# Starting the first expert's early blocks one attention step sooner, from eight tiles of routing

**Trace summary.** How to read it: one execution, slowest core, us unless ns; L and a number is a source line. 1 busy time by engine, 2 the same in 40 slices (tenths; PEclk the granted TensorE clock), 3 DMA queues, 4 the chain that set the end, 5 groups by cost and what they waited for, 6 DMA issues and landing times.

```text
span 587.7 us, 13275 instructions
## 1 busy us (share of the span) xinstructions
PE 523.3 (89%) x3198; PEld 450.5 (77%) x3199; DVE 345.3 (59%) x882; ACT 281.3 (48%) x699; POOL 283.1 (48%) x371
## 2 busy tenths in 40 slices
PE   2578888999999588999999997999999999999990
PEld 1456776887878467788888886788888888988880
DVE  1844888888888366756464357646435534346430
ACT  1167888787878333344443255235335323244320
POOL 4231225556463537467475346756644654336221
PEclk9789999999999669999999999999999999999996
DMA  7891000100001202026313654271262221531101
GB/s 226 235 409 59 20 19 19 37 19 27 27 27 29 35 21 54 11 37 191 81 28 47 187 171 125 73 203 20 40 193 62 36 45 26 145 106 29 25 11 25
DMA packets 29544, 46.67 MB, mean 79 GB/s; under 512 B 10150, under 2 KB 25024, under 8 KB 29248
## 3 DMA queue, kind: packets, MB, share of 16 engines
q1 hardware_dynamic: 17888, 35.78, 18.6%
q0 software_dynamic: 8960, 9.51, 10.2%
q10 hardware_dynamic: 2656, 0.91, 0.7%
HBM read 34.58 MB, written 11.61 MB: 79 GB/s over the span
## 4 chain that ended last, share of the span: by engine, by line
PE 64%; ACT 13%; DVE 6%; DMA 5%; issue 4%; POOL 1%; SPq 0%; ACTq 0%; POOLq 0%; DVEq 0%
PE psum L1383 15%; PE psum L1384 14%; PE psum L1385 14%; ACT p_sb L745 9%; PE psum L1298 6%; DMA w_raw<-in_experts 4%; PE psum L1432 4%; PE psum L1246 4%; PE psum L1241 2%; ACT uT L734 1%; PE psum L1445 1%; ACT qT L710 1%; PE psum L1262 1%; PE psum L1253 1%; ACT rows L739 1%
## 5 line engine op out<-in xcount | busy, mean ns | idle before, releaser
L1383 PE MATMUL psum<-w_hi,tb_hi 128*128 (+1 forms) x288 | 116.8, 405 | 2.7 <-DVE tb_lo L1025 1.7
L1385 PE MATMUL psum<-w_hi,tb_lo 128*128 (+1 forms) x288 | 112.6, 391 | 0.0
L1384 PE MATMUL psum<-w_lo,tb_hi 128*128 (+1 forms) x288 | 112.6, 391 | 0.0
L779 ACT ACTIVATE silu<-psum 128x512 f32<-128x512 f32 x72 | 43.1, 599 | 132.7 <-PE psum L1385 124.9
L1383 PE MATMUL psum<-w_hi,aT_hi 128*128 (+1 forms) x288 | 84.6, 294 | 4.1 <-DVE aT_lo L1036 4.1
L1036 DVE TENSOR_TENSOR aT_lo<-psum,aT_hi 128x512 fp32r<-128x512 f32 x72 | 46.5, 686 | 60.5 <-ACT aT_hi L784 50.8
L1384 PE MATMUL psum<-w_lo,aT_hi 128*128 (+1 forms) x288 | 81.5, 283 | 0.0
L1385 PE MATMUL psum<-w_hi,aT_lo 128*128 (+1 forms) x288 | 81.4, 283 | 0.0
L667 POOL DMA_INDIRECT out_x<-o_sb,add_at x36 | 59.6, 1656 | 34.2 <-POOL add_at L665 31.8
L745 ACT ACTIVATE p_sb<-s_sb,s_negmax 128x77 f32<-128x77 f32 x256 | 65.5, 349 | 1.9 <-DVE s_negmax L953 1.9
L1383 PEld LDWEIGHTS psum<-w_hi,tb_hi 128*128 128x128 f32 x288 | 54.2, 188 | 13.3 <-issue 4.1
(11 more groups left out here) (184 smaller groups left out, 1008.7 us busy)
## 6 DMA issues: line engine op xcount, KB each, us to landing
w_raw<-in_experts SPq DMA_DIRECT2D x24, 768.0 KB
w_raw<-in_experts SPq DMA_DIRECT2D x2, 3072.0 KB, 17.4
z_rows<-zeros SPq DMA_DIRECT2D x1, 2176.0 KB, 8.7
x_sb<-in_x SPq DMA_DIRECT2D x8, 256.0 KB, 5.2
z_rows<-rows SPq DMA_DIRECT2D x16, 128.0 KB
out_x<-x_sb SPq DMA_DIRECT2D x16, 128.0 KB
ceil_f<-in_mask ACTq DMA_DIRECT2D x2, 308.0 KB, 11.5
out_x<-o_sb,add_at POOLq DMA_INDIRECT x36
```

Source lines behind the costliest of these rows:

```text
L779: nc.scalar.activation(silu[:, half, :], bank[half_banks(b, half)[0]], ACT.Silu).then_inc(silu_done, 1)
L1383: nc.tensor.matmul(dst, hi, weights(w_hi, slot, at, cols), start=first, stop=False)
L1384: nc.tensor.matmul(dst, hi, weights(w_lo, slot, at, cols), start=False, stop=False)
L1385: return nc.tensor.matmul(dst, lo, weights(w_hi, slot, at, cols), start=False, stop=last)
```

**Starting point.**

- median time: 592.94 us
- profiled execution: time / span: 589.26 us / 587.7 us
- granted TensorE clock, mean: 0.965 of full
- busy share: PE, VectorE, ScalarE, GpSimd: 89%, 59%, 48%, 48%
- chain that ended last, by engine: PE 64%, ACT 13%, DVE 6%, DMA 5%, issue 4%
- blocks run (`x36` scatter-adds): 36

**Task.**

```python
x = x + attention(layernorm(x), ctx, ctx, mask)          # 16 heads, 77 keys
u = layernorm(x)
h = u + layernorm(u) * ln1 @ attn_w.T
t = layernorm(h) * ln2
top_vals, top_idx = top_k(t @ gate_w.T, 2)
rw = softmax(top_vals)
for e in range(8):                                       # weights: 1024 x 256 (two), 256 x 1024
    out += rw_of(e) * (silu(t @ gate_proj[e].T) * (t @ up_proj[e].T)) @ down_proj[e].T
x = x + h + out
```

**Modification.** The early blocks are built from eight tiles in place of nine, and everything about them stands one step further forward: gathers in steps 16, 17, 19 and 20, first transposes in step 17, first gate product in step 18. The buffer `ze`, which the early gathers write, lay over buffers that the last exponentials still used (a wait on `p_done`); it now lies over `ctx_sb` and `qT`, with a wait on `s_done` only for the third gather. The split of expert 0's weights into high and low parts, done in four pieces of 1536 columns at the end of steps 4 to 7 (ScalarE) and 5 to 8 (VectorE), is done in twelve pieces of 512 columns, in the middle of steps 4 to 15 and 5 to 16. So that single steps can be addressed, the loops end at step 14 and the rest is unrolled.

```diff
-EARLY, EARLY_TILES = 4, 9
+EARLY, EARLY_TILES = 4, 8
-SILU_TILES, LAST_IN_RANKS = 13, 11
+SILU_TILES, LAST_IN_RANKS = 12, 11
+UNROLLED_FROM, FIRST_PIECES = 14, 12
+def in_steps(it, first, last):
+    n = number(it)
+    return not isinstance(n, int) or first <= n < last
-def pipeline(eng, body, count, lag, first, unroll=2, begin=0):
-    rounds = (count - first) // unroll
+def pipeline(eng, body, count, lag, first, unroll=2, begin=0, last=None):
+    rounds = ((last or count) - first) // unroll
+        ctx_sb = tile_sb("ctx_sb", [P, BATCH, D])
         qT = tile_sb("qT", [P, 2, KD, P])
-        ctx_sb = tile_sb("ctx_sb", [P, BATCH, D])
+        sb("up_to_ctx_sb", [P, 1040])
         ze = sb("ze", [P, EARLY, D])
-            return r * WCOLS // 4, WCOLS // 4
+            return r * (WCOLS // FIRST_PIECES), WCOLS // FIRST_PIECES
 # SyncE: ten tiles stored ahead of the early lists, not eleven
-            pipeline(sp, store, EARLY_TILES + 1, 0, 0)
-            store(Step((EARLY_TILES + 1) // 2, (EARLY_TILES + 1) % 2, 2))
+            pipeline(sp, store, EARLY_TILES + 2, 0, 0)
 # GpSimd
-                if at_step(it, 17):
+                if at_step(it, 16):
...
-                    pool.wait_ge(p_done, PT_ROUNDS * TILES)
                     pool.wait_ge(blk_early, 16 * EARLY)
                     nc.gpsimd.tensor_copy(gather_at[:, :, :], blk[:, 0:EARLY, 0:1]).then_inc(ate_done, 1)
                     wait_apart(pool, ate_done, 1, pool_met)
                     gather_early(0)
-                if at_step(it, 18):
+                if at_step(it, 17):
                     gather_early(1)
+                if at_step(it, 19):
+                    pool.wait_ge(s_done, 2 * TILES)
+                    gather_early(2)
                 if at_step(it, 20):
-                    gather_early(2)
-                if at_step(it, 21):
                     gather_early(3)
 # ScalarE, between the outputs of MIX and LN2 (before: behind the exponentials, 4 <= it < 8)
+                if in_steps(it, 4, 4 + FIRST_PIECES):
+                    at, cols = split_columns(number(it) - 4)
+                    act_e.wait_ge(w_in[0], 16)
+                    nc.scalar.activation(weights(w_hi, 0, at, cols), weights(w_raw, 0, at, cols), ACT.Copy).then_inc(hi_first, 1)
...
+                if at_step(it, 17):
+                    tb_out(block_(0))
                 if at_step(it, 18):
-                    tb_out(block_(0))
-                if at_step(it, 19):
                     tb_out(block_(1))
                     silu_out(block_(0), 0)
+                if at_step(it, 19):
                     silu_out(block_(0), 1)
                 if at_step(it, 20):
                     aT_out(block_(0), 0)
+                    aT_out(block_(0), 1)
                     silu_out(block_(1), 0)
-                if at_step(it, 21):
-                    aT_out(block_(0), 1)
 # VectorE, ahead of the scores (before: at the end of the step, 5 <= it < 9)
+                if in_steps(it, 5, 5 + FIRST_PIECES):
+                    at, cols = split_columns(number(it) - 5)
+                    dve.wait_ge(hi_first, number(it) - 4)
+                    nc.vector.tensor_tensor(weights(w_lo, 0, at, cols), weights(w_raw, 0, at, cols),
+                                            weights(w_hi, 0, at, cols).bitcast(F32), ALU.subtract).then_inc(lo_first, 1)
...
+                if at_step(it, 18):
+                    tb_pieces(block_(0))
                 if at_step(it, 19):
-                    tb_pieces(block_(0))
+                    tb_pieces(block_(1))
+                    act_out(block_(0), 0)
                 if at_step(it, 20):
-                    act_out(block_(0), 0)
                     act_out(block_(0), 1)
-                    tb_pieces(block_(1))
 # TensorE
-                        pe.wait_ge(tb_done, KD * min(number(t7) - LAST_IN_RANKS, 2))
+                        pe.wait_ge(tb_done, KD * 2)
...
-                if at_step(it, 20):
-                    up_(block_(0), 1)
-                if at_step(it, 21):
-                    aT_(block_(0), 1)
...
+                if at_step(it, 17):
+                    tb_(block_(0))
                 if at_step(it, 18):
-                    tb_(block_(0))
-                if at_step(it, 19):
-                    pe.wait_ge(place_done, 13)
                     tb_(block_(1))
                     gate_(block_(0), 0)
                     up_(block_(0), 0)
+                if at_step(it, 19):
                     gate_(block_(0), 1)
+                    up_(block_(0), 1)
                 if at_step(it, 20):
                     aT_(block_(0), 0)
+                    aT_(block_(0), 1)
                     gate_(block_(1), 0)
                     up_(block_(1), 0)
                 if at_step(it, 21):
                     down_(block_(0), 0)
+                    down_(block_(0), 1)
...
-                    pe.wait_ge(lo_first, 4)
+                    pe.wait_ge(lo_first, FIRST_PIECES)
...
             pe.wait_ge(silu_done, 3)
...
-            down_(block_(0), 1)
             tb_(block_(2))
```

More of the change, by code:

```diff
@@ L613, in tiles @@
                     gather_early(0)
-                if at_step(it, 18):
+                if at_step(it, 17):
                     gather_early(1)
+                if at_step(it, 19):
+                    pool.wait_ge(s_done, 2 * TILES)
+                    gather_early(2)
                 if at_step(it, 20):
-                    gather_early(2)
-                if at_step(it, 21):
                     gather_early(3)
-            pipeline(pool, tiles, TILES, SCATTER, SCATTER)
+            pipeline(pool, tiles, TILES, SCATTER, SCATTER, last=UNROLLED_FROM)
             def split(expert, slot):
@@ L784, in aT_out @@
                 nc.scalar.activation(aT_hi[:, c.par, 4 * half:4 * half + 4, :], bank[aT_bank(c, half)], ACT.Copy).then_inc(aTh_done, 1)
-            pipeline(act_e, tiles, TILES, LIST, SCATTER)
+            pipeline(act_e, tiles, TILES, LIST, SCATTER, last=UNROLLED_FROM)
             for k in range(KD):
@@ L1093, in _ @@
                                             slots[0:rows_, c0:c1, :].unsqueeze(3).to_broadcast(shape), ALU.mult).then_inc(v_split, 1)
-            pipeline(dve, tiles, TILES, LIST, SCATTER + 2, begin=QK)
+            pipeline(dve, tiles, TILES, LIST, SCATTER + 2, begin=QK, last=UNROLLED_FROM)
             steps_done = [0]
@@ L1463, in down_ @@
                     last.then_inc(y_ps, 1)
-            pipeline(pe, tiles, TILES, LIST, SCATTER)
+            pipeline(pe, tiles, TILES, LIST, SCATTER, last=UNROLLED_FROM)
             pe.wait_ge(silu_done, 3)
```

**Effect.** Run time went down by 2.9%.

The kernel after takes 575.63 us (median of 4 runs, 572.53 to 576.52) beside 592.31 us before (4 runs, 588.66 to 594.7); the ratio is 0.9714 (95% interval 0.9652 to 0.9777). It is faster by 16.7 us, about twice what was forecast, and outside the range. The profiled execution took 575.58 us (span 574.0 us, against 587.7 us).

The account below looks back on a forecast made before the run. TensorE was taken as bound in the drain by a chain through VectorE, GpSimd and ScalarE, and almost always busy elsewhere. Wait 4, clock 3 to 4, step 1, split 0 to 2 lost: 8.5 us less, 584.5 us (578 to 591).

Parts of the forecast that it names:

- The wait: Drain, GpSimd's step 17: early lists land one step sooner, so TensorE's 4.51 us for o_sb shrink below 1: about 4 us.
- The half clock: Products between 200 and 210 us: at high clock 9.95 us need about 5, of which 3 to 4 us count.
- The split of expert 0: ScalarE's order in the attention steps: twelve small pieces fall in steps where TensorE is nearly full, 0 to 2 us lost.
- The step sooner: Block 0 in the drain: one step less of waiting fills gaps that are left, about 1 us.
- A 37th block: Expert blocks: fewer real rows in the early list need another block of about 10 us, 603 us; chance of slower 0.11.

Follow-up runs that it names:

- the kernel with the filler: The kernel before, with 17 products nobody reads on TensorE in step 18, where it waits for o_sb; GpSimd's wait stays: 589.71 us beside 590.93, ratio 0.9974.

**Why the prediction was right about the wait and wrong about the time.**

The forecast was 584.5 us (578 to 591) from 592.94; measured were 575.63 us. The direction and the main cause were right, two terms were too small, and one had the wrong sign.

**Main cause.** In the kernel before, GpSimd stood 6.42 us in step 17, waiting for the last softmax exponentials before it could gather over their buffers. The next tile's norm waited behind it, and behind that VectorE's o_sb (the attention output that TensorE transposes next) and TensorE, for 4.51 us. TensorE then ran at half clock, 0.59 of full on average from 191 to 216 us. With that wait removed alone, the kernel took 581.99 us instead of 590.93, and the drain, from the last score products to the count product that ends the routing, 39.78 us instead of 49.73. By these medians that is 8.9 us, about half of the 16.7 us.

- **The wait, put at about 4 us: right.** With the wait removed alone the o_sb transposes start 9.26 us after the last scores instead of 13.95, 4.7 us sooner.
- **The half clock, put at 3 to 4 us because the drain stays bound by its chain: too small.** From o_sb to the count product it takes 35.78 us before and 30.52 us with the wait removed alone. TensorE's busy time for the same products falls from 30.54 to 25.24 us, its idle time stays (5.24 and 5.28 us): 5.3 us, all of it in busy time, and the chain hid none of it. With the wait kept and TensorE filled with products that nobody reads, the value products behind o_sb also kept their 1.20 us (2.19 us before), so the half clock came with TensorE's idle time and not with the wait as such. The Trainium skill's page "TensorE: Matmul & The Clock Gate" (section "HAM oscillation — how this bites in real kernels") prices the loss as the throttled time times one half. By that estimate a granted clock of 0.59 over 25 us (0.41 x 25) costs 10.3 us before, and 1.8 us without the wait, where it is 0.93, so that 8.5 us would have come back. The trace gives 5.3 us, as TensorE was busy only 16.80 and 20.83 us of the 25 us: on busy time alone the same estimate is 0.41 x 16.80 less 0.07 x 20.83, or 5.4 us.
- **The split of expert 0, put at 0 to 2 us lost: the step that failed, in its sign.** The prediction compared busy shares of windows, and did not look at what stands next to the piece in ScalarE's order. A large piece (1.48 us) stood right ahead of qT (the queries of the next score products), so TensorE idled 1.72 us there instead of 0.34. With the spread split alone, the four steps with a large piece took 4.84 us less together, the nine steps behind them 1.53 us more, and the kernel takes 585.96 us instead of 590.93 (ratio 0.9937, interval 0.9901 to 0.9974). So this term is 3.3 us won. The forecast's sum took nothing off for it: 4, 3.5 and 1 us make its 8.5 us already.
- **The step sooner, put at 1 us: too small by the medians, but not clear of noise.** The kernel without it took 580.75 us, the kernel after 577.78 us on the same chip, 3.0 us apart. In one pair of traces the two end alike (573.9 and 574.0 us), in the other the kernel without it has a second stretch at half clock in the drain and is 2.3 us longer. So the products of block 0 in step 18 add little to one good execution. That they keep the clock up in more executions is what the runs' mean clocks suggest (0.961 to 0.972 without, 0.966 to 0.976 with), and is not shown step by step.
- **A 37th block, the way to a slower time: it did not come.** The trace after has 36 scatter-adds, as before. Its price of 603 us put the block of 10 us on top of the 592.94 us before, without the 8.5 us that the change was to win.

The range was too narrow for what it rested on: each term had been read from one trace, and the half clock, the split and the step all came out on the same side of what had been put down for them.

Open stays why the medians of wait and split together (579.29 and 580.75 us) are only 1.2 to 2.7 us below that of the wait alone (581.99), though the split by itself shortens the steps by 3.3 us, and one trace of the two together shows the full sum, a span of 573.9 us. Which executions lose the clock, and where, one trace for each set of runs can't show.

**What to carry to other kernels.**

Look for an engine that serves two chains in one order (here GpSimd, gathers and norms), and give the side job a place whose last reader is long done: moving one buffer, to drop a wait that only protected its place, was worth 8.9 us here. Before a large side job is put between two steps, see which instruction follows it on that engine and who waits for that one; in twelve pieces, ahead of the exponentials and not right ahead of qT, the same work cost 3.3 us less. Price an idle stretch of TensorE with the products that run after it at half clock, and count only the time in which TensorE is busy there.

**What was not expected of the hardware.**

The starts of executions differ more than the terms in dispute. In the trace of the kernel with the filler, which changes nothing before step 18, the last scores come at 188.30 us, 4.6 us later than in the kernel before. Its windows show a granted clock of 0.84 and 0.95, where the kernel before had 1.00 in this stretch:

```profile
40.00:60.00 20.00, 17.52 (x101) 14.68 (x100) 9.39 (x23) 15.33 (x48) 2.72 (x7) 0.84 0.32 134
60.00:100.00 40.00, 34.38 (x216) 28.10 (x214) 31.91 (x85) 30.63 (x93) 12.99 (x26) 0.95 0.06 18
```

Nineteen unchanged runs of the kernel before spread from 587.08 to 594.27 us, the three fastest at mean clocks of 0.965 to 0.968, the three slowest at 0.949 to 0.957. A single trace is therefore poor for the total, and the drain of one kernel too differed between two traces (39.78 and 42.77 us) by one stretch at half clock.
